# Projection and norm of a two-stage attention kernel: whole groups on TensorE, and the weights' root and halves spread between groups

**Profile.** The page is one execution under the profiler, slowest core; times in us unless marked ns, Lnnn a source line. Parts: engine busy times, 40 slices in busy tenths (PEclk is TensorE's granted clock), DMA queues, the critical chain, the costliest instruction groups (busy, mean ns, idle before and its releaser), DMA issues. The chain is left out here.

```text
span 2368.9 us, 70097 instructions
## 1 busy us (share of the span) xinstructions
PE 2175.2 (92%) x30463; PEld 1267.9 (54%) x30463; DVE 1629.5 (69%) x2474; ACT 1202.3 (51%) x2182; POOL 1070.4 (45%) x682
## 2 busy tenths in 40 slices
PE   3999799999999985999799999999983999999999
PEld 1555555555655564555555555555562555555554
DVE  4766669997989364766669997999366555555554
ACT  1010337777778821010337777777823555555554
POOL 1857305777677861857306777677860000000000
PEclk9999899999999986999899999999985999999999
DMA  7000232110100056000232110100066132324220
GB/s 193 1 1 21 59 130 60 40 30 15 35 20 12 8 189 164 1 1 22 61 133 56 39 32 13 35 20 12 10 188 212 55 98 67 109 55 110 70 88 16
DMA packets 139912, 147.10 MB, mean 62 GB/s; under 512 B 45150, under 2 KB 134534, under 8 KB 138086
## 3 DMA queue, kind: packets, MB, share of 16 engines
q1 hardware_dynamic: 132992, 140.77, 20.5%
q10 hardware_dynamic: 6602, 1.74, 0.4%
HBM read 103.05 MB, written 39.23 MB: 60 GB/s over the span
## 5 line engine op out<-in xcount | busy, mean ns | idle before, releaser
L1336 ACT ACTIVATE probs<-banks 128x512 f32<-128x512 f32 (+1 forms) x1300 | 705.0, 580 | 173.0 <-PE banks L1427 123.5
L1283 POOL TENSOR_TENSOR group_sums<-probs 128x1024 f32<-128x1024 f32 (+1 forms) x276 | 640.9, 2325 | 285.9 <-ACT probs L1336 243.9
L1348 DVE TENSOR_REDUCE top<-banks 128x3 f32<-128x1536 f32 (+5 forms) x364 | 576.6, 1584 | 105.9 <-PE banks L1397 57.0
L1427 PE MATMUL banks<-q_terms,k_terms 97*32 97x256 f16 (+1 forms) x10384 | 470.5, 268 | 6.3 <-ACT probs L1336 1.5
L1446 PE MATMUL banks<-probs,rows 128*32 128x256 f32 (+2 forms) x5792 | 394.1, 352 | 1.7 <-ACT sums L1320 0.6
L1427 PEld LDWEIGHTS banks<-q_terms,k_terms 97*32 97x32 f16 x10384 | 231.7, 95 | 209.3 <-ACT probs L1336 102.2
L418 POOL TENSOR_TENSOR scores<-biased,nmask 112x1008 f32<-112x1008 f32 x112 | 234.3, 2105 | 166.6 <-DVE biased L514 110.6
L1954 PE MATMUL banks<-xs,w_sb 128*128 128x448 f16 x1344 | 275.2, 355 | 8.1 <-DVE xs L1882 5.3
L1976 PE MATMUL banks<-hid,w_sb 128*128 128x448 f16 x1344 | 272.4, 353 | 0.0
L1894 DVE SCALAR_TENSOR_TENSOR weighed<-gel,up_h,comb_b 128x896 f32<-128x896 f32 x112 | 129.0, 1152 | 144.6 <-ACT gel L1789 144.3
L1349 DVE TENSOR_REDUCE top<-banks 128x1 f32<-128x512 f32 (+5 forms) x364 | 226.5, 622 | 0.0
(11 more groups left out here) (187 smaller groups left out, 2470.4 us busy)
## 6 DMA issues: line engine op xcount, KB each, us to landing
comb_b<-comb_rows SPq DMA_DIRECT2D x14, 1792.0 KB
base<-in_x SPq DMA_DIRECT2D x6, 1568.0 KB, 15.1
q_terms<-parts SPq DMA_DIRECT2D x144, 64.0 KB
rows<-in_x SPq DMA_DIRECT2D x4, 1568.0 KB, 8.4
stream_rows<-tiles SPq DMA_DIRECT2D x14, 448.0 KB, 3.2
tiles_again<-stream_rows SPq DMA_DIRECT2D x14, 448.0 KB, 8.7
normed_t<-turned_sb SPq DMA_DIRECT2D x14, 448.0 KB, 2.7
resid_t<-turned_sb SPq DMA_DIRECT2D x14, 448.0 KB, 3.6
```

The lines of the kernel that those rows point to most:

```text
L1283: engine.tensor_tensor(total, first, probs[:, step % STEPS, :, 0:w], ALU.add).then_inc(sum_done[name], 1)
L1336: act.activation(probs[0:keys, step % STEPS, h:h + heads, at:w], scores_at(ps[ST[slot[u] % len(ST)]], s, j, heads), ACT.Exp, scale=rate).t ...
L1348: dve.tensor_reduce(top[0:rows, r % 2, 0:HC - 1, kb], banks[0:rows, TRIO:TRIO + HC - 1, 0:w], AX.X, ALU.max).then_inc(max_done, 1)
L1427: mm = pe.matmul(bank[lane:lane + span, col + at:col + w], k_terms[c][:, h + k, 128 * tile + lane:128 * tile + lane + span], q_terms[:, b, ...
```

**Starting point.**

- time, median of 3 runs: 2369.48 us (2368.87 to 2371.05)
- the profiled execution's own time: 2370.71 us
- its span: 2368.9 us
- mean granted TensorE clock: 0.959
- PE / DVE / ACT / POOL busy: 2175.2 / 1629.5 / 1202.3 / 1070.4 us
- TensorE's busy share over the span: 92%
- first image: `project(0)` begins, `multiply(0)` begins, `multiply(1)` begins: 229.78, 288.54, 292.37 us

**Task.**

```python
x = x + conv_attention(group_norm(x))          # its last step, proj_w, is in this stage
t = to_tokens(x)                               # 3136 tokens of 256 channels
n = (t - mean(t)) / sqrt(var(t) + 1e-5)        # per token
qkv = n @ w_qkv + b_qkv                        # 256 x 768 weights
q, k, v = split(qkv, 3)                        # go to the causal attention
```

**Patch.** On TensorE the loop goes by groups: four times `project`, then the sums of squares where they are due (behind the third and the fourth group's projections), then four times `turn` of the group two back. On ScalarE the root comes behind the fifth group's `std` and before the copies of the fourth, and the high halves are made one kind (q, k, v) at a time, in steps 5, 6 and 7, again ahead of the copies. On VectorE the low halves are made one kind at a time, at the head of steps 6 and 7 and behind step 7. TensorE's wait for all low halves ahead of `multiply(0)` becomes a wait for the kind in each `multiply`, and one for all three ahead of the values. The biases have a semaphore of their own, so that GpSimd's squares wait for the weights alone.

```diff
@@ sync, gpsimd
-                sp.dma_start(qkb[:], ...).then_inc(w_in, 16)
-            sp.dma_start(b_row[:], ...).then_inc(w_in, 16)
+                sp.dma_start(qkb[:], ...).then_inc(b_in, 16)
+            sp.dma_start(b_row[:], ...).then_inc(b_in, 16)
-            pool.wait_ge(w_in, 48)
+            pool.wait_ge(w_in, 16)
             pool.tensor_tensor(squares[:], w[:], w[:], ALU.mult).then_inc(squares_done, 1)
@@ scalar
+                if g == 4:
+                    act.wait_ge(longest_done, 2)
+                    act.activation(norm[:], longest[:], ACT.Sqrt, scale=float(CH)).then_inc(norm_done, 1)
+                if g >= 5:
+                    kind = g - 5
+                    act.wait_ge(chain, 4)
+                    act.activation(w_halves[:, 0, :, kind * CH:(kind + 1) * CH], w[:, :, kind * CH:(kind + 1) * CH], ACT.Copy,
+                                   scale=factors[:, kind:kind + 1]).then_inc(w_hi, 1)
                 if g:
                     for i in range(GT * (g - 1), GT * g):
                         act.wait_ge(turned, i + 1)
...
-                if g == 4:
-                    act.wait_ge(longest_done, 2)
-                    act.activation(norm[:], longest[:], ACT.Sqrt, scale=float(CH)).then_inc(norm_done, 1)
-                if g == 5:
-                    for kind in range(3):
-                        act.wait_ge(chain, 4)
-                        act.activation(w_halves[:, 0, ...], w[...], ACT.Copy, scale=factors[:, kind:kind + 1]).then_inc(w_hi, 1)
@@ vector
+            def split_weights(kind):
+                cols = slice(kind * CH, (kind + 1) * CH)
+                dve.wait_ge(w_hi, kind + 1)
+                dve.scalar_tensor_tensor(out=w_halves[:, 1, :, cols], ...).then_inc(w_lo, 1)
                 if g == 3:
-                    dve.wait_ge(w_in, 48)
+                    dve.wait_ge(b_in, 32)
...
-                if g == 6:
-                    for kind in range(3):
-                        cols = slice(kind * CH, (kind + 1) * CH)
-                        dve.wait_ge(w_hi, kind + 1)
-                        dve.scalar_tensor_tensor(out=w_halves[:, 1, :, cols], ...).then_inc(w_lo, 1)
+                if g >= 6:
+                    split_weights(g - 6)
...
+            split_weights(2)
             dve.wait_ge(b_up, 2)
@@ tensor
             def multiply(m):
...
+                pe.wait_ge(w_lo, kind + 1)
...
-            for i in range(NT):
-                if i == 2 * GT:
+            for g in range(NS):
+                for i in range(GT * g, GT * (g + 1)):
+                    project(i)
+                if g == 2:
                     pe.wait_ge(ones_set, 1)
                     pe.wait_ge(squares_done, 1)
                     add_squares((0, 1))
-                if i == 3 * GT + 2:
+                if g == 3:
                     pe.wait_ge(longest_done, 1)
                     add_squares((2,))
-                project(i)
-                if i >= 2 * GT:
-                    turn(i - 2 * GT)
+                if g > 1:
+                    for i in range(GT * (g - 2), GT * (g - 1)):
+                        turn(i)
             for i in range(NT - 2 * GT, NT - GT):
                 turn(i)
-            pe.wait_ge(w_lo, 3)
             multiply(0)
             for i in range(NT - GT, NT):
                 turn(i)
             for m in range(1, UNITS):
                 multiply(m)
+            pe.wait_ge(w_lo, 3)
```

More of the change, by code:

```diff
@@ L697, in project_qkv @@
         p_ready, p_done, ts_done, agg_done = sem("b_p_ready"), sem("b_p_done"), sem("b_ts_done"), sem("b_agg_done")
+        b_in = sem("b_b_in")
         w_in, std_done, rstd_done, xhat_done = sem("b_w_in"), sem("b_std_done"), sem("b_rstd_done"), sem("b_xhat_done")
@@ L721, in _ @@
             with nc.allow_non_contiguous_dma(reason="a bias by channel"):
-                sp.dma_start(qkb[:], b_qkv[0:2 * CH].rearrange("(c p) -> p c", p=128)).then_inc(w_in, 16)
-            sp.dma_start(b_row[:], b_qkv.rearrange("(a c) -> a c", a=1).broadcast_to([128, 3 * CH])).then_inc(w_in, 16)
+                sp.dma_start(qkb[:], b_qkv[0:2 * CH].rearrange("(c p) -> p c", p=128)).then_inc(b_in, 16)
+            sp.dma_start(b_row[:], b_qkv.rearrange("(a c) -> a c", a=1).broadcast_to([128, 3 * CH])).then_inc(b_in, 16)
             for g in range(NS):
@@ L764, in _ @@
                         act.activation(x_halves[:, 0, :, i * PT:(i + 1) * PT], turn_bank, ACT.Copy).then_inc(turned_evac, 1)
-                if g == 4:
-                    act.wait_ge(longest_done, 2)
-                    act.activation(norm[:], longest[:], ACT.Sqrt, scale=float(CH)).then_inc(norm_done, 1)
-                if g == 5:
-                    for kind in range(3):
-                        act.wait_ge(chain, 4)
-                        act.activation(w_halves[:, 0, :, kind * CH:(kind + 1) * CH], w[:, :, kind * CH:(kind + 1) * CH], ACT.Copy,
-                                       scale=factors[:, kind:kind + 1]).then_inc(w_hi, 1)
             act.wait_ge(b_up, 2)
@@ L791, in _ @@
             dve.wait_ge(proj_in, 32)
+            def split_weights(kind):
+                cols = slice(kind * CH, (kind + 1) * CH)
+                dve.wait_ge(w_hi, kind + 1)
+                dve.scalar_tensor_tensor(out=w_halves[:, 1, :, cols], in0=w[:, :, cols], scalar=factors[:, kind:kind + 1],
+                                         in1=w_halves[:, 0, :, cols], op0=ALU.mult, op1=ALU.subtract).then_inc(w_lo, 1)
             for g in range(NS + 1):
                 if g == 3:
-                    dve.wait_ge(w_in, 48)
+                    dve.wait_ge(b_in, 32)
                     dve.tensor_reduce(most_bias[:], b_row[:].rearrange("p (k c) -> p k c", k=3), AX.X, ALU.max, apply_absolute_value=True)
@@ L812, in _ @@
                         dve.tensor_scalar(qkb_up[:, cols], qkb[:, cols], factors[:, kind:kind + 1], None, ALU.mult).then_inc(b_up, 1)
-                if g == 6:
-                    for kind in range(3):
-                        cols = slice(kind * CH, (kind + 1) * CH)
-                        dve.wait_ge(w_hi, kind + 1)
-                        dve.scalar_tensor_tensor(out=w_halves[:, 1, :, cols], in0=w[:, :, cols], scalar=factors[:, kind:kind + 1],
-                                                 in1=w_halves[:, 0, :, cols], op0=ALU.mult, op1=ALU.subtract).then_inc(w_lo, 1)
+                if g >= 6:
+                    split_weights(g - 6)
                 if g < NS:
```

**Outcome.** Run time went down by 0.98%.

| | before | after |
|---|---|---|
| time, median | 2369.18 us (4 runs) | 2345.32 us (2342.02 to 2350.48, 4 runs) |
| ratio | | 0.9902, 95% interval 0.9881 to 0.9922 |
| profiled execution: its own time, its span | 2370.71, 2368.9 us | 2344.78, 2343.0 us |
| mean granted TensorE clock | 0.959 | 0.962 |
| first image: start of `project(0)` to start of `multiply(1)` | 62.59 us | 48.57 us |

The kernel became faster by 23.9 us, 1.0%. The last two rows are the stage, read from TensorE's timeline. The stretch ends at `multiply(1)`, because from there TensorE runs through to the next stage without a listed wait in either kernel. It became shorter by 14.02 and 13.77 us, 27.8 us together.

The account below looks back on a forecast made before the run. TensorE was taken as longest but held up by VectorE, itself waiting for ScalarE. Per image 17.2 us less 2.8 and 0.9 us gives 13.5 us, for two 27 us: 2369.5 - 27 = 2342.5 us; 8 in 10 between 2335 and 2352 us.

Parts of the forecast that it names:

- The two idle stretches of VectorE: VectorE's waits for ScalarE's root (4.1 us) and high halves (6.9 us), 11.0 us together, should nearly vanish.
- TensorE's 13.4 us of waits removed: In TensorE's stage: 10.4 us for normalised tiles and 3.0 us for a free bank, all counted as removed.
- 3.7 us of new ones: New TensorE waits: 2.8 us for ScalarE's copies and about 0.9 us where VectorE is still late.
- The wait for ScalarE's copies: Each group's fourth turn waits for the copies of its first: about 0.4 us in seven groups, 2.8 us.
- VectorE's lateness at the end: In steps 5 and 6 VectorE is still late, costing TensorE about 0.9 us.
- The clock gives back 3.8 us for an image: Full TensorE speed returns about 2.5 us from 270 to 280 us and about 1.3 us in the first product.
- The first product of six matmuls: TensorE's first product, 2.45 us for 6 matmuls, would give back about 1.3 us at full speed.
- Turning by whole groups takes away the short waits: TensorE's short waits at each group's first turn go, since the normalised group is then a step old.
- Net 13.5 us for an image: Stage gain for each image: 17.2 us returned, less new waits of 2.8 us and about 0.9 us.
- shifted rigidly: Everything behind the stage is the same matmul stream and should shift rigidly with the gain.
- The feared case: Turning in blocks makes every turn wait for a copy at half clock: near 2376 us; slower given 0.02.

**Why the prediction was right, and what in it was off.**

The stage, in what follows, is the stretch of TensorE from the start of `project(0)` to that of `multiply(1)`. It took 62.6 us for each image before and 48.6 and 48.8 us after.

The main cause of the 23.9 us: ScalarE did two short pieces of work for VectorE, the root and the high halves of the weights, only behind bulk copies that themselves waited for TensorE. Before, VectorE idled 4.1 us for the root and 6.9 us for the high halves of the weights, and TensorE waited 3.0 us for a free bank and 6.8 us at once for a normalised tile behind that. With the root alone moved ahead of the copies the kernel took 2356.78 us against 2370.26 us. With the halves also moved and spread, the waits per kind and the biases' own semaphore, but TensorE's order as before, it took 2346.58 us. The whole change took 2345.32 us. The move of the high halves was not tried apart from the waits per kind, so of the 10.2 us between root alone and TensorE's old order only the part of the waits (below) has a number of its own.

In the kernel before, the last maximum that the root needs was ready at 258.2 us (257.81 + 0.42), and ScalarE took the root at 267.77 us, behind a copy. The high halves came behind the copies of the next group, and VectorE stood idle before each (rows of VectorE and ScalarE in order of time):

```profile
257.81 0.42 DVE L800 TENSOR_REDUCE longest<-banks 128x1 f32<-128x256 f32 x1
...
267.53 0.35 ACT L764 ACTIVATE x_halves<-banks 128x224 f16<-128x224 f32 x1
267.77 0.21 ACT L768 ACTIVATE norm<-longest 128x3 f32<-128x3 f32 x1
268.01 0.58 DVE L803 TENSOR_TENSOR bound<-norm,most_bias 128x3 f32<-128x3 f32 x1 [4.09 <-ACT norm L768]
...
280.16 0.35 ACT L764 ACTIVATE x_halves<-banks 128x224 f16<-128x224 f32 x1
280.40 1.94 ACT L772 ACTIVATE w_halves<-w_qkv,factors 128x512 f16<-128x512 f32 x3
281.15 2.08 DVE L817 SCALAR_TENSOR_TENSOR w_halves<-w_qkv,factors,w_halves 128x512 f16<-128x512 f32 x3 [6.85 <-ACT w_halves L772]
```

Point by point, with what was said and what was found:

- **The two idle stretches of VectorE should nearly vanish (11.0 us for an image).** They did: no wait for either is left. This also fits the Trainium skill, "PSUM — Partial Sum Buffer", section "Engine vs sequencer instructions", which says that the queues of ScalarE and VectorE are strictly first in, first out. The trace of before agrees: the root ran 9.5 us after its input was there, right behind a group's copies.
- **TensorE's 13.4 us of waits removed, 3.7 us of new ones, net 9.7 us.** TensorE's waits in the stage were 14.4 us before: the sum had left out 0.74 us ahead of the second sum of squares and 0.2 us in the last turns. After, they came to 3.7 us in the first image and 4.3 us in the second, so the net was 10.7 and 10.1 us. The forecast of the new waits was right in total for the first image, but its parts were not quite. The wait for ScalarE's copies, 0.4 us for which the prediction had given no row, was 0.40 us as said, but in four or five groups rather than seven (1.6 us, and one more of 0.40 us that is put down to VectorE). VectorE's lateness at the end, 1.7 us (1.50 + 0.21), was twice the 0.9 us allowed.
- **The clock gives back 3.8 us for an image.** The stage became 14.0 and 13.8 us shorter and the waits explain 10.7 and 10.1 us of it, so about 3.3 and 3.6 us came from matmuls at the higher level. The first product of six matmuls, which was to give back 1.3 us, took 2.45 us before; after, it took 2.31 us in the first image and 1.30 us in the second, so it gave back 1.15 us in one image and hardly anything in the other.
- **Turning by whole groups takes away the short waits.** It does. The sum counted three waits of 0.69 us as removed and 2.8 us of new ones against them, and so gave this part of the change no gain. Measured, it is worth little: with TensorE's old order put back the stage took 49.5 and 49.4 us instead of 48.6 and 48.8 us. Done alone on the kernel before, it gave 5.4 us of the whole kernel and 2.2 and 2.4 us of the stage. Its gain and that of the moved root and halves therefore overlap and do not add up.
- **No term for the wait per kind of weights.** The sum let the first product begin as soon as its turns were done and had no price for what that hangs on. With the wait for all three low halves put back, the product waited 3.22 us, the stage took 3.4 us more for each image and the kernel 2349.91 us, 4.6 us more than the whole change.
- **Net 13.5 us for an image, 27 us in all, shifted rigidly.** The stage became shorter by 14.0 and 13.8 us, a little more than said. The time fell by 23.9 us, a little less, but the measured interval reaches from 18.5 to 28.2 us and holds the 27 us. In the profiled executions the stage gave 27.8 us and the span 25.9 us, so the rigid shift held only to about 2 us. The stretch between the two stages, where the diff moves nothing but waits for the weights, was 824.9 us before and 827.1 us after. The difference goes together with the granted clock at one place: in the 75 us that begin 600 us behind `multiply(1)` it was 0.77 before and 0.72 after. In the kernel with TensorE's old order put back it was 0.69 there and the stretch took 827.9 us; in the kernels of the three other experiments it was 0.77 or 0.78 and the stretch took 824.0 to 825.6 us. With one trace of each kernel this looks like scatter of the untouched part; that it is no price of the change is not shown.

The predicted 2342 us (2335 to 2352 us) missed the measured median by 3.3 us. The four runs of the changed kernel lie 8.5 us apart, so a miss of this size says nothing about the mechanism, and that the total came so near owes something to luck: the low price of VectorE's lateness and the high one of the copies cancel, and the two waits left out make up for a clock that gave back less. The feared case, a wait for a copy at every turn and half the clock for the whole stage, did not come: in the trace only the fourth turn of a group waits for a copy, with three banks in use. The earlier start of the squares on GpSimd (5.43 us behind `project(0)` instead of 6.45 us) was not tried by itself. The squares were done at 238.98 us before and their sums began at 240.34 us; after, it was 238.73 and 245.53 us. TensorE waited for them in neither kernel, so they were off the path.

**What to carry to other kernels.**

A short instruction whose result another engine needs should stand in its engine's program as soon as its input is there, ahead of bulk copies that wait for somebody else. Look for it where the view of waits shows the busier engine idle for a tiny tile, and follow what the engine that made it did between the arrival of the input and the instruction. When work is spread into pieces, split the waits for it as well, or the first consumer still waits for the last piece.

**What the runs showed of the hardware.**

The granted clock did not follow the same gaps in the same way. In the changed kernel both images have the same waits of TensorE near the stage's end, 0.40, 1.50 and about 0.2 us. In the first image the six matmuls of the first product then took 2.31 us, at the level of 1.2 GHz (granted clock 0.53 from 275.4 to 277.5 us). In the second image they took 1.30 us, at the level of 2.4 GHz (granted clock 1.00 from 1140 to 1160 us). TensorE's timeline, first image and then second:

```profile
273.89 0.41 PE L881 MATMUL banks<-ident,xhat 112*128 112x112 f32 x2 [1.50 <-DVE xhat L842]
274.51 1.05 PE L881 MATMUL banks<-ident,xhat 112*128 112x112 f32 x6 [0.21 <-DVE xhat L842]
275.40 2.31 PE L895 MATMUL banks<-x_halves,w_halves 128*128 128x448 f16 x6
```

```profile
1150.31 0.41 PE L881 MATMUL banks<-ident,xhat 112*128 112x112 f32 x2 [1.50 <-DVE xhat L842]
1150.93 1.06 PE L881 MATMUL banks<-ident,xhat 112*128 112x112 f32 x6 [0.20 <-DVE xhat L842]
1151.82 1.30 PE L895 MATMUL banks<-x_halves,w_halves 128*128 128x448 f16 x6
```

With TensorE's old order put back, one wait of 1.77 us stood there, and the clock stayed at 1.00 from 270 to 290 us. The start of the stage differs too: two projections at the slow level in the first image, nearly three in the second, so that the fourth projection began 5.2 and 6.0 us behind the first. The Trainium skill, "TensorE: Matmul & The Clock Gate", Part 1, says that how many matmuls run slowly before the clock rises changes from run to run of one kernel; here it differs between two passes through the same code in one execution. Each of these two differences between the images is about 1 us (2.31 against 1.30 us, 6.0 against 5.2 us). An estimate of what the clock gives back was here good to about that for each gap and no better.
